# Value products ahead of the queries' turns in each turn of a pipelined attention

### Which function is being tuned?

```python
q = apply_axial_rope(q, pos_map)
k = apply_axial_rope(k, ctx_pos_map)
scale = 1.0 / np.sqrt(HEAD_DIM).astype(np.float32)
logits = jnp.einsum('bqhd,bkhd->bhqk', q, k) * scale
w = jax.nn.softmax(logits, axis=-1)
attn = jnp.einsum('bhqk,bkhd->bqhd', w, v)
attn = attn.reshape(b, n, N_HEADS * HEAD_DIM)
return attn @ Wout + bout
```

### What does the change do?

In PE's turn `values` is issued ahead of `turn_queries`, and in ScalarE's turn `copy_o`, which copies the output of `values`, ahead of `copy_queryT`, which copies the turned queries. The waits in these four functions stay as they are; VectorE and GpSimd are left as they were.

```diff
@@ attention_turn of PE @@
                     if live(-2):
                         logit_cols(i - 2, (k + 2) % SLOTS, 0, j)
                         logit_cols(i - 2, (k + 2) % SLOTS, 1, j)
+                if live(-3):
+                    values(i - 3, (k + 1) % SLOTS)
                 if live(-1):
                     turn_queries(i - 1, (k + 3) % SLOTS)
-                if live(-3):
-                    values(i - 3, (k + 1) % SLOTS)
@@ attention_turn of ScalarE @@
                 if live(-2):
                     exponentials(i - 2, (k + 2) % SLOTS, 0)
+                if live(-3):
+                    copy_o(i - 3, (k + 1) % SLOTS)
                 if live(-1):
                     copy_queryT(i - 1, (k + 3) % SLOTS)
-                if live(-3):
-                    copy_o(i - 3, (k + 1) % SLOTS)
```

### What does the profiler show before the change?

One profiled execution on the slowest core, in us unless ns is written; L12 is line 12 of the kernel. 1 busy time (PEld: TensorE's weight loads), 2 busy tenths in 40 slices (PEclk: granted clock), 3 DMA queues, 4 the chain that ended last, 5 costly groups with the idle time before them and its releaser, 6 DMA issues.

```text
span 434.9 us, 7300 instructions
## 1 busy us (share of the span) xinstructions
PE 372.9 (86%) x2252; PEld 215.9 (50%) x2252; DVE 296.8 (68%) x499; ACT 241.5 (56%) x439; POOL 217.6 (50%) x330
## 2 busy tenths in 40 slices
PE   5587587978886898899999489999999999899997
PEld 2034443444442433356657365555555555465477
DVE  2949999796988666324343888688888888417445
ACT  2565889879692062122221225788888888734111
POOL 0002589999999003788864065765555554210000
PEclk9766699999999899999999795899999999989999
DMA  6069913333432302332112300000000000000002
GB/s 189 0 198 373 324 58 137 145 144 109 132 112 99 126 2 97 82 87 62 52 48 95 134 2 0 2 3 2 0 0 0 0 0 2 0 2 2 0 26 72
DMA packets 18761, 31.72 MB, mean 73 GB/s; under 512 B 3883, under 2 KB 11731, under 8 KB 18739
## 3 DMA queue, kind: packets, MB, share of 16 engines
q1 hardware_dynamic: 17298, 27.51, 19.0%
q0 software_dynamic: 1440, 3.93, 3.2%
HBM read 27.25 MB, written 4.19 MB: 72 GB/s over the span
## 4 chain that ended last, share of the span: by engine, by line
PE 54%; DVE 12%; POOL 11%; issue 10%; DMA 8%; ACT 2%; SPq 0%; POOLq 0%; DVEq 0%; ACTq 0%
PE ps L746 8%; POOL rot L1534 7%; PE ps L625 6%; DMA c_rows<-bc_saved_rows 6%; PE ps L711 5%; POOL read L1534 4%; PE ps L699 4%; PE ps L732 3%; PE ps L722 3%; PE ps L834 3%; PE ps L858 3%; PE ps L643 3%; PE ps L579 3%; DVE delta L1160 2%; DVE stats L1130 2%
## 5 line engine op out<-in xcount | busy, mean ns | idle before, releaser
L1408 DVE TENSOR_REDUCE row_max<-ps 128x4 f32<-128x1024 f32 x64 | 78.0, 1221 | 22.4 <-PE ps L711 22.4
L1534 POOL TENSOR_TENSOR read<-state,c_rows 128x1024 f32<-128x1024 f32 x16 | 51.2, 3217 | 19.5 <-DVE state L1193 19.5
L1534 POOL TENSOR_TENSOR rot<-u,c_rows 128x1024 f32<-128x1024 f32 x15 | 43.6, 2921 | 6.0 <-DVE u L1193 5.7
L711 PE MATMUL ps<-turnedT 24*128 24x256 f32 x256 | 41.4, 367 | 1.7 <-DVE row_max L1408 0.7
L487 PE MATMUL ps<-rot,consts 128*128 128x512 f32 x64 | 32.4, 633 | 7.7 <-POOL rot L1534 7.7
L487 PE MATMUL ps<-read,consts 128*128 128x512 f32 x64 | 32.0, 623 | 6.4 <-POOL read L1534 6.2
L1193 DVE TENSOR_TENSOR_SCAN state<-decay,ps 128x1024 f32<-128x1024 f32 x15 | 33.4, 2264 | 5.5 <-PE ps L468 5.5
L732 PE MATMUL ps<-queryT,turnedT 26*128 26x256 f32 x256 | 33.3, 336 | 4.4 <-ACT drive L1066 1.3
L1066 ACT ACTIVATE state<-ps 128x1024 f32<-128x1024 f32 x32 | 32.8, 1025 | 4.9 <-PE ps L732 3.7
L1066 ACT ACTIVATE drive<-ps 128x1024 f32<-128x1024 f32 x32 | 32.8, 1025 | 4.5 <-PE ps L732 3.5
L711 PEld LDWEIGHTS ps<-turnedT 24*128 24x128 f32 x256 | 22.3, 193 | 20.8 <-issue 9.5
(11 more groups left out here) (225 smaller groups left out, 874.3 us busy)
## 6 DMA issues: line engine op xcount, KB each, us to landing
c_rows<-bc_saved_rows SPq DMA_DIRECT2D x16, 512.0 KB, 3.8
gu_w<-in_gu_w SPq DMA_DIRECT2D x9, 512.0 KB, 8.7
drive<-bc_saved_rows SPq DMA_DIRECT2D x8, 512.0 KB, 4.9
down_w<-in_down_w SPq DMA_DIRECT2D x9, 256.0 KB, 9.0
x_tok<-in_x SPq DMA_DIRECT2D x1, 1024.0 KB, 6.2
scaled_rows<-decay SPq DMA_DIRECT2D x4, 256.0 KB, 2.3
read<-routed_rows SPq DMA_DIRECT2D x4, 256.0 KB, 3.5
out<-x_tok SPq DMA_DIRECT2D x8, 128.0 KB, 1.7
```

The costliest lines, as they stand in the source:

```text
L711: ins = mm(ps[:, ROW_BANKS[g], j * L:(j + 1) * L], rowsT[rows_of(g, SPLIT), k, j * P:(j + 1) * P], keysT[rows_of(g, SPLIT), k, :], start=T ...
L1408: vec.tensor_reduce(row_max[:, k % 2, :, 2 * pair:2 * pair + 2].rearrange("p j g -> p g j"), ps[:, ROW_BANKS[2 * pair]:ROW_BANKS[2 * pair] ...
L1534: pl.tensor_tensor(products[k][:, et, :], states[k][:, et, :], c_rows[:, k, :], ALU.mult) \
```

### What were the times without the change?

| | us |
|---|---|
| time, median of 3 runs (433.2 to 435.13) | 433.59 |
| the profiled execution's own time | 436.71 |
| its span | 434.9 |
| PE busy | 372.9 (86%) |
| DVE (VectorE) busy | 296.8 (68%) |
| ACT (ScalarE) busy | 241.5 (56%) |
| POOL (GpSimd) busy | 217.6 (50%) |

### What happened to the run time?

Run time went up by 1.4%.

The kernel after takes 440.95 us (median of 4 runs, 438.85 to 442.38), against 433.59 us before: 7.36 us more by the medians. The ratio, which is taken over the runs and not from the two medians (these alone would give 1.0170), is 1.0144 with a 95% interval from 1.0101 to 1.0187, so the loss is clear of the scatter, and its size is known to about 2 us either way. The profiled execution of the kernel after has a span of 439.1 us, against 434.9 us.

The account below looks back on a forecast made before the run. The prediction took a loop of waits between VectorE and PE to bound the attention, 3.62 us a turn growing to about 3.85. 30 turns at 0.2 to 0.26 us add 6 to 7.8 us: 440.3 us, between 436.0 and 445.0.

Parts of the forecast that it names:

- What PE waits for: PE's value products: no work removed, PE's wait moves from the shift's low part (L1424) to the division (L1436).
- The size for one turn: Attention turn: value products start 0.26 us behind the point where PE went on before; 3.62 becomes about 3.85 us.
- The number of turns: Attention: both products and turns live in 30 turns, at 0.2 to 0.26 us each, 6 to 7.8 us.
- The loop: VectorE's low part, PE's query turns and value products, next row maxima: repeats every 3.62 us, takes the delay in whole.
- The copy of the queries: Queries' copy close ahead of the next stack turn, same bank: wait lies beside the longer loop; range's upper end.
- The other side: Value products: division already done, they cover the low part's wait, 4.9 us go, giving 428.7 us; faster had 0.06.

### Why was the prediction right?

The main cause: in the new order PE stands at the value products until VectorE has divided the group before, and VectorE does that division 0.2 us behind the low part of the shift, for which PE waited before. Both operations come right after the row maxima, and the next row maxima come right after PE's work, so what VectorE does between them lies on a loop, and the delay is paid in every turn: 3.62 us became 3.87 us in the turns read, and the attention's row maxima, from first to last, went from 113.6 to 120.8 us. The proof is the pair in which the division reads other data and the value products do not wait for it, so that the attention is left out of the result. With the new order it takes 431.88 us, and with the old order 433.77 us, where the kernel before took 433.81 us beside them; the 7.36 us that the new order costs in the real kernel (440.95 against 433.59 us) are gone.

- **What PE waits for.** The prediction said that the change moves no work but exchanges the operation on which PE's wait falls, from the low part to the division. The trace shows it: the low part ends at 343.71 and the division at 343.89, and PE starts its loads of the value products at 344.01, 0.12 us behind the division. The chain of waits runs through the division in all 23 turns read. The wait of PE's matmuls for the division is 6.3 us in 23 turns.
- **The size for one turn.** It put the start of the value products 0.26 us behind the point where PE went on before, and the turn at 3.85 us; the turn measured 3.87 us, and 3.89 us in the mean of 22 turns against 3.61 us before, so the step is 0.25 to 0.28 us.
- **The number of turns.** It took 30 turns at 0.2 to 0.26 us, that is 6 to 7.8 us, for a time of 440.3 us. The time came out 7.36 us longer, at 440.95 us, and the stretch of the row maxima of the 32 groups 7.2 us longer. That the forecast lies within 1 us is in part luck: the loss of one turn was at or above the upper end of the forecast, and the turns that paid were fewer. By the program 29 of the 30 have a division to wait for, and over the whole attention the trace shows the wait in 25.
- **The loop.** It held that the loop takes the delay in whole, and read the chain as running through VectorE's low part and PE in each turn. The first is borne out: a kernel with the old order, in which VectorE divided ahead of the low part, lost about as much without any change on PE, 439.86 us against 432.91 us. The delay counts by being between the row maxima and what PE waits for, not by which of the two PE operations waits. The second holds only in part: before the change the chain went through the low part in 4 of 25 turns and stayed on PE in the others, with PE busy for 9.64 of 10 us. Yet in 23 turns of nearly the same stretch PE's weight loads for the query turns waited for the low part, so PE's own work and the loop were of nearly one length, and the loop had next to no slack to take up a delay. With more slack a part of the delay should have been absorbed; no run tried that, and the prediction did not look at it.
- **The copy of the queries.** It said that the queries' copy, now closer to the next turn of the stack, makes a wait that lies beside the longer loop. That wait is there, up to 0.3 us in 18 turns, and with the division out of the way it stays (up to 0.3 us in 19 turns) while the turn is 3.57 us. So it costs nothing against the kernel before.
- **ScalarE's half of the change.** The new order on PE alone, with ScalarE's copies in their old order, took 441.29 us, a ratio of 1.0221 (1.0155 to 1.0288) against 1.0144 (1.0101 to 1.0187) for the whole change. ScalarE's half neither helped nor hurt by an amount that the runs can tell.
- **The other side.** It named 428.7 us as the time if the division were already done, with the value products covering the wait for the low part. That state was built by untying the division, and it gave 431.88 us, a ratio of 0.997 whose interval (0.9932 to 1.0009) still holds 1. The attention's row maxima fit the direction (111.5 us from first to last, against 113.5 us untied in the old order), but the 4.9 us of waits on PE's weight loads were not worth 4.9 us: the turn read only fell from 3.62 to 3.57 us, since in that state the chain runs over PE's own work and the 0.12 to 0.3 us ahead of the turn of the stack. The waits of the weight loads were mostly hidden behind matmuls still at work here: the load waited for the low part in 23 turns, and the chain went through the low part in 4.

One expectation of the experiments was wrong. Dividing ahead of the low part in the new order was to win 0.3 to 0.4 us a turn and won 0.08 us (3.87 to 3.79 us), because the division started about 0.34 us after the start of the reciprocal that it uses in either order, and the low part had been lying in that gap all along.

Why the value products wait for a division of another group at all: they write one half of PSUM bank 1 while VectorE reads the other. The Trainium skill, page "PSUM — Partial Sum Buffer", section "PSUM bank collisions raise a hardware error", says that two engines must not touch one bank in the same 32-partition quadrant at once, even in different columns, so PSUM is to be guarded by bank and quadrant and not by address. No run here shows such a collision; that the wait is kept for the bank's sake is the reason why it was taken away by giving the division other data, and not by dropping it alone.

### What carries over to other kernels?

Before two pieces of work change places on a busy engine, compare what each waits for, and at what time the releasing engine gets there in its own turn: the one that waits for the later event holds up everything behind it, and if a loop over two engines sets the turn, or is nearly as long as what sets it, this is paid in every turn. Stages that a program makes wait for each other because they share a PSUM bank are tied in this way even where they handle different groups; here 0.2 us on VectorE made 7.36 us. To see whether a wait sets the time, take away its reason in both orders and compare the pair: here a second wait of nearly the same size in the same trace (5.3 us beside 6.3 us) made none of the loss.

### What did the runs show of the hardware?

On VectorE the distance from the start of a reciprocal on 128x8 elements to the start of the division that uses it was 0.34 us with one small operation in between (343.30 to 343.64) and 0.35 us with another (343.32 to 343.67). Small operations that do not need the result of the one before them started 0.07 to 0.13 us behind its start (343.25, 343.32 and 343.45 in the kernel after). Another dependent pair, the high and the low part of the shift, took 0.20 us from start to start in the kernel after (343.25 to 343.45), so the distance is to be read for each pair. Here the pair of reciprocal and division is better counted by its 0.34 us than by the 0.20 us that the reciprocal's row shows, and an independent operation in the gap cost almost nothing.
